# A five-stage decoder: place of the entry weights, clearing of padded tiles, and order of VectorE's work in the second cross attention

## What was changed

The second attention computes the entry weights in slot 10 instead of 12, before the output projection and the transposes of that slot, and turns the tokens in slot 8 instead of 11. VectorE takes the logits at the end of slot 10, subtracts their maxima in slot 11, and computes the shares in slot 12; the sums stay in slots 14 and 15. The zeros of kp, qp, v and kT come from an array of zeros in HBM over four DMAs, which SyncE issues after two of the attention's three signals; GpSimd's memsets, and the waits ahead of them, are gone. In the cross attention VectorE's statistics of the output rows come after the queries' bias, and for later rounds both sums come after them; the queries are normed between the two sums.

```diff
-    T_SLOT, W_SLOT, E_SLOT, C_SLOT = 11, 12, 16, 20
+    T_SLOT, W_SLOT, E_SLOT, C_SLOT = 8, 10, 16, 20
...
                 project(bu, u)
+            if b is not None and b + 1 < B and n == W_SLOT:
+                pe.wait_ge(ring_out, place[b + 1, "t", 0] + 1)
+                pe.wait_ge(pj_out, b * NU + n + FIRST_UNITS)
+                entry_weights(b + 1)
             bm, m = pair_behind(slot, 6)
             if bm is not None:
                 project_out(bm, m)
...
                 turn(e)
-            if b is not None and b + 1 < B and n == W_SLOT:
-                pe.wait_ge(ring_out, place[b + 1, "t", 0] + 1)
-                pe.wait_ge(pj_out, b * NU + n + FIRST_UNITS)
-                entry_weights(b + 1)
...
-            if b is not None and b + 1 < B and n == W_SLOT:
+            if b is not None and b + 1 < B and n == W_SLOT + 2:
                 entry_exps(b + 1)
...
             nc.vector.drain()
+
+        def entry_less_max():
             after(nc.vector.tensor_reduce(lmax, w4, AX_X, ALU.max))
...
-            if coming and n == W_SLOT:
-                entry_logits(b + 1)
             bu, u = unit_behind(slot, 0)
             if bu is not None:
                 bias_in(bu, u)
...
                 norm_in(bu, u)
+            if coming and n == W_SLOT:
+                entry_logits(b + 1)
             if coming and n == W_SLOT + 1:
+                entry_less_max()
+            if coming and n == W_SLOT + 2:
                 entry_shares(b + 1)
-            if coming and W_SLOT + 2 <= n < W_SLOT + 2 + HC:
-                entry_sums(b + 1, n - W_SLOT - 2)
+            if coming and W_SLOT + 4 <= n < W_SLOT + 4 + HC:
+                entry_sums(b + 1, n - W_SLOT - 4)
...
-            if slot == LAST - 3:
-
-                pool.wait_ge(ring_ps, place[B - 1, "u", LAST_TURNED] + 1)
-                pool.wait_ge(pj_ps, B * NU)
-            if slot - LAST in (-3, -2, -1, 0, 1):
+            if slot - LAST in (0, 1):
                 next(ahead)
...
             if b + 1 < B:
                 queries_in(b + 1)
-            sums(b, 0)
+            if b:
+                row_stats()
+            else:
+                sums(b, 0)
             if b + 1 < B:
                 queries_meansq(b + 1)
+            if b:
+                sums(b, 0)
+            if b + 1 < B:
+                queries_normed(b + 1)
             sums(b, 1)
             nc.vector.drain()
             nc.vector.reciprocal(rs, rs)
-            if b + 1 < B:
-                queries_normed(b + 1)
...
-        nc.gpsimd.memset(kp, 0.0)
-        nc.gpsimd.memset(qp, 0.0).then_inc(kp_cleared, 1)
-        yield
-        nc.gpsimd.memset(kT[:, 0:2], 0.0)
-        yield
-        nc.gpsimd.memset(kT[:, 2:4], 0.0).then_inc(cleared, 1)
-        yield
         root(kms, 1, krs, kssum, krq)
-        nc.gpsimd.memset(v, 0.0).then_inc(v_cleared, 1)
...
+    def clear(sp, zeros):
+
+        sp.dma_start(kp.rearrange("p t n -> p (t n)"), zeros[:, 0:NT * NH * 32]).then_inc(kp_cleared, 16)
+        sp.dma_start(qp.rearrange("p t n -> p (t n)"), zeros[:, 0:NT * NH * 32]).then_inc(kp_cleared, 16)
+        sp.dma_start(v, zeros[:, 0:B * H]).then_inc(v_cleared, 16)
+        sp.dma_start(kT.rearrange("p c n -> p (c n)"), zeros[:, 0:NQ * B * 4 * SC]).then_inc(cleared, 16)
...
                     load_xattn1(sp)
-                    for signal, count in used:
+                    for signal, count in used[0:2]:
                         sp.wait_ge(signal, count)
+                    e_clear(sp, d_in["zeros"])
+                    sp.wait_ge(*used[2])
                     load_gates(sp, 1)
...
+    z["zeros"] = np.zeros((P, 4 * B * 4 * SC), np.float32)
```

More of the change, by code:

```diff
@@ L2593, in scalar @@
         act.wait_ge(kt_ps, 1)
-        act.wait_ge(cleared, 1)
+        act.wait_ge(cleared, 16)
         for i in (0, 1):
@@ L2652, in values_in @@
             dve.wait_ge(v_ps, half + 1)
-            dve.wait_ge(v_cleared, 1)
+            dve.wait_ge(v_cleared, 16)
             for odd in range(2):
@@ L2692, in add_x, with row_stats @@
                                     ALU.add).then_inc(y_taken, 1)
+        def row_stats():
             nc.vector.drain()
@@ L2707, in vector @@
         dve.wait_ge(krq, 1)
-        dve.wait_ge(kp_cleared, 1)
+        dve.wait_ge(kp_cleared, 32)
         rms(kp, ks, krs, gk, kp_ready)
@@ L2714, in vector @@
         dve.wait_ge(kt_ps, 1)
-        dve.wait_ge(cleared, 1)
+        dve.wait_ge(cleared, 16)
         for i in (2, 3):
@@ L2781, in gpsimd @@
         norm_end(nc, g, r, mv, rstd, rows_of(g, B - 1, NT), NT).then_inc(normed, 1)
-    return Stage(tensor, scalar, vector, gpsimd), normed
+    def clear(sp, zeros):
[3 more added lines that the diff above has]
+        sp.dma_start(kT.rearrange("p c n -> p (c n)"), zeros[:, 0:NQ * B * 4 * SC]).then_inc(cleared, 16)
+    return Stage(tensor, scalar, vector, gpsimd), normed, clear
 class Shared:
@@ L3017, in _ @@
                     c.gpsimd(pool)
+        d_in = d
         def last_stages():
             d, used, d_rows, d_left = attn1(nc, g)
-            e, e_rows = xattn1(nc, g, d_rows, d_left)
+            e, e_rows, e_clear = xattn1(nc, g, d_rows, d_left)
             f, _, store = ffn(nc, g, "f_", 1, e_rows)
```

## The computation

```python
# second attention, per sequence of 256 tokens
q = apply_rope(rmsnorm(x @ Wq + bq, qn_w), pos)
w_cmp = softmax((x @ Wcmp + bcmp).reshape(B, 64, 4), axis=-1)      # weights of the entries
entries = einsum('bcr,bcrh->bch', w_cmp, x.reshape(B, 64, 4, 256))
ck = apply_rope(rmsnorm(entries @ Wk + bk, kn_w), block_ends)
cv = entries @ Wv + bv
# sparse part: softmax over the 8 best entries; local part: softmax over a band of 128 tokens
out = ((ctx_sparse + ctx_local) * 0.5) @ Wo + bo

# second cross attention (context of 64 tokens)
q = rms_norm(x @ Wq + bq, gq)
k = rms_norm(context @ Wk_img + bk_img, gk_img)
v = context @ Wv_img + bv_img
out = softmax(q k^T / 4) v @ Wo + bo       # per head
```

## The kernel as it stood

| what | value |
|---|---|
| time, median of 3 runs | 1715.15 us (1713.02 to 1718.06) |
| profiled execution: own time, span | 1715.92 us, 1714.1 us |
| TensorE (PE), VectorE (DVE) busy | 1552.1 us (91%), 1057.9 us (62%) |
| ScalarE (ACT), GpSimd (POOL) busy | 774.9 us (45%), 776.3 us (45%) |
| mean granted TensorE clock | 0.966 of full |
| HBM traffic | 74 GB/s over the span |
| DVE L2158, DVE L2162 at 1400.98 and 1401.67 us | 0.17 us, 0.35 us |
| PE L2423, eight matmuls, at 1461.94 us | 1.89 us |
| DVE L2677, one sum, at 1449.11 us | 1.21 us |
| POOL L2767, memset of v, at 1425.97 us | 0.95 us |
| first load of the next weights (SPq L2927), issued | 1400.53 us |

### One profiled run, no edit

How to read it: one execution, slowest core, us unless ns; L and a number is a source line. 1 busy time by engine, 2 the same in 40 slices (tenths; PEclk the granted TensorE clock), 3 DMA queues, 4 the chain that set the end, 5 groups by cost and what they waited for, 6 DMA issues and landing times. The chain is left out here.

```text
span 1714.1 us, 23674 instructions
## 1 busy us (share of the span) xinstructions
PE 1552.1 (91%) x7370; PEld 1128.9 (66%) x7370; DVE 1057.9 (62%) x2782; ACT 774.9 (45%) x1900; POOL 776.3 (45%) x908
## 2 busy tenths in 40 slices
PE   7989769999999999999986889989989988999998
PEld 6888547877777777647463556656656667854646
DVE  4798447777777776633314777777767765653331
ACT  3565357878778777310102444444444444321010
POOL 4996245656656665201013656656746662210101
PEclk9999979999999999999998999999999999899999
DMA  8443383322322330610022000000000021000000
GB/s 307 173 177 153 122 362 123 123 99 99 123 108 78 136 123 24 237 61 1 1 88 62 1 1 1 1 1 1 1 1 1 1 112 50 1 1 1 13 1 13
DMA packets 37196, 127.68 MB, mean 74 GB/s; under 512 B 6128, under 2 KB 22768, under 8 KB 24400
## 3 DMA queue, kind: packets, MB, share of 16 engines
q1 hardware_dynamic: 37072, 126.17, 19.6%
HBM read 104.14 MB, written 22.02 MB: 74 GB/s over the span
## 5 line engine op out<-in xcount | busy, mean ns | idle before, releaser
L126 POOL TENSOR_TENSOR x_and_work<-x_and_work 128x512 f32<-128x512 f32 (+1 forms) x22 | 23.5, 1069 | 414.2 <-DVE x_and_work L118 413.7
L1788 PE MATMUL ps<-big,x_and_work 128*128 128x512 f32 x384 | 187.6, 613 | 2.4 <-DVE big L2126 2.4
L804 ACT ACTIVATE x_and_work<-ps 128x512 f32<-128x512 f32 (+1 forms) x68 | 40.6, 597 | 237.4 <-PE ps L699 237.4
L1813 PE MATMUL ps<-consts,x_and_work 128*128 128x128 f32 x532 | 87.7, 289 | 59.3 <-POOL x_and_work L1770 23.2
L1600 POOL TENSOR_TENSOR x_and_work<-x_and_work 128x512 f32<-128x512 bf16 x64 | 74.0, 1156 | 141.5 <-DVE x_and_work L1643 141.5
L920 DVE TENSOR_TENSOR x_and_work<-ps,x_and_work 128x512 f32<-128x512 f32 (+1 forms) x66 | 45.6, 691 | 138.7 <-PE ps L705 137.9
L699 PE MATMUL ps<-x_and_work,side 128*128 128x512 f32 (+1 forms) x272 | 130.2, 601 | 0.0
L1813 PEld LDWEIGHTS ps<-consts,x_and_work 128*128 128x128 f32 x532 | 62.9, 146 | 101.3 <-POOL x_and_work L1770 42.8
L1216 PE MATMUL ps<-ring,xq 128*128 128x512 f32 x384 | 117.9, 438 | 11.5 <-issue 6.8
L705 PE MATMUL ps<-x_and_work,side 128*128 128x512 f32 (+1 forms) x272 | 128.2, 594 | 0.0
L734 PE MATMUL ps<-big,x_and_work 128*128 128x256 f32 (+1 forms) x544 | 125.5, 388 | 0.0
(11 more groups left out here) (331 smaller groups left out, 4119.0 us busy)
## 6 DMA issues: line engine op xcount, KB each, us to landing
ring<-blocks SPq DMA_DIRECT2D x48, 1024.0 KB, 4.9
blocks<-ring SPq DMA_DIRECT2D x20, 1024.0 KB, 3.9
wproj<-blocks SPq DMA_DIRECT2D x8, 1024.0 KB, 12.5
side<-in_f_wg SPq DMA_DIRECT2D x2, 2112.0 KB, 8.9
side<-in_f_wu SPq DMA_DIRECT2D x2, 2112.0 KB, 12.3
big<-in_b_wproj SPq DMA_DIRECT2D x1, 4096.0 KB, 29.1
big<-in_f_wd SPq DMA_DIRECT2D x2, 2048.0 KB, 13.8
big<-in_b_wq SPq DMA_DIRECT2D x1, 2048.0 KB, 13.0
```

Source lines behind the costliest of these rows:

```text
L1788: last = nc.tensor.matmul(ps[:, PJ_BANK[u % 2], :], xT[:, b % 2, c, t * P:(t + 1) * P], wt[:, c, cols], start=c == 0, stop=c == HC - 1)
L1813: last = nc.tensor.transpose(ps[:, BANK[n % 2], a * P:(a + 1) * P], tile, ident)
```

## Timing with the edit

Run time went down by 0.83%.

The changed kernel takes 1703.2 us (median of 4 runs, 1701.31 to 1704.15) against 1716.61 us before (median of 4 runs, 1713.02 to 1719.21): 13.4 us less, a ratio of 0.9917 with a 95% interval of 0.9901 to 0.9934. The profiled execution took 1703.38 us with a span of 1701.3 us, at a mean granted clock of 0.97.

A forecast was written before the change was run, and what follows sets the result against it. The prediction took a chain of short steps between engines, none full, as the bound, with stalls counting where TensorE idles. Memsets 6 us, entry weights 3 us and cross attention 1 us sum to 10 us: 1705 us, range 1698 to 1712.

The forecast's parts named there:

- The memsets: End of the second attention: without GpSimd's memsets, short VectorE operations give about 3.9 us, most of 1.85 us, and 0.95 us; together 6 us.
- The memset of v: Second attention: GpSimd's clearing of v stands on the chain of waits too, so removing it was counted at 0.95 us.
- The entry weights: Second attention, three batches: the new place takes away VectorE's wait for the weights; 1 us net per batch, 3 us.
- TensorE's miss of 1.74 us: Each of three batches: after VectorE's wait for the entry weights, TensorE misses 1.74 us behind GpSimd's rotation.
- VectorE's wait of 3.29 us: Each of three batches: VectorE waits 3.29 us because TensorE computes the entry weights last in its slot; the change removes it.
- the new wait for the PSUM bank: One slot after the entry weights: the projection must wait until VectorE has emptied the bank, roughly 1 us.
- The cross attention: Second cross attention: TensorE idles 1.73 us before the normed queries' transposes, behind two sums; reordering gains 1 us over three rounds.
- the variance steps: Cross attention, rounds after the first: these steps take the removed sum's place on the path, leaving about 0.3 us of gain.
- The opening claim: Stretches the change touches: no single engine is full; a chain of short steps from engine to engine sets the end.
- The way to the other side: Attention: TensorE loses 3 us per batch at the bank, the end stall moves to the transfers' landing; 1722 us; slower: 0.04.

## Looking back

### Why the prediction held, and which sizes were off

The forecast was 1705 us, 10 us less than before, made of three terms: 6 us for GpSimd's memsets, 3 us for the entry weights, 1 us for the cross attention. Measured were 1703.2 us, 13.4 us less than the 1716.6 us of the kernel before timed beside it. Two causes of nearly the same size made the gain. Without GpSimd's memsets the end of the attention took 6.1 us less. With TensorE computing the weights of the entries earlier, the 60 heads from the 2nd to the 62nd took 5.6 us less from trace to trace, and 6.8 us less on the mean of all traces.

**The memsets, forecast 6 us: right in mechanism and size.** While GpSimd wrote zeros, two VectorE scalings of 0.17 and 0.35 us took 2.17 and 2.45 us, TensorE idled 3.86 us behind them, and its next eight projections took 3.74 us at a granted clock of 0.52 instead of 1.99 us at 1.00. With the zeros by DMA the stretch from the 62nd to the 63rd of 64 heads fell from 14.99 to 9.32 us (5.7 us), and the one from the 64th head to the end of the attention by another 0.4 us. The memset of v, priced at 0.95 us, stood in the latter, so at most half of that price came back. With the memsets alone put back into the changed kernel, the stretch from the 62nd to the 63rd head took 14.88 us again, and the kernel 1711.2 us. With only the zeros changed, it took 9.32 us, and the kernel 1711.8 us against 1717.7 us before. "Without GpSimd's memsets I expect both VectorE operations at their short lengths" holds only in part: they take 0.39 and 0.72 us, and other GpSimd work overlaps them in the trace.

When the memsets were replaced by GpSimd subtractions of the same length, the stretch took 11.74 us, and both stretches together lost 3.5 us where the memsets lose 6.0 us. So the prediction's cause, the memset, is in good part the time that GpSimd is busy there with anything. What the memset costs beyond that, 2.5 us by these two runs, is uncertain in size, because the subtractions also waited for GpSimd's earlier work to drain and so came later.

The Trainium skill, "SBUF — State Buffer", section "Who interferes with whom", says that VectorE's scalar operations can enter a mode that uses the port pair shared with GpSimd, and that the engine that comes second is then blocked for the whole instruction. The trace of the kernel before agrees in the order: the first scaling began at 1404.61 us, 0.25 us after a GpSimd operation on tensors, and came second. It was held for longer than that one instruction of 0.61 us, through the two memsets behind it, and ended at 1406.78 us, 0.02 us after the second.

**The entry weights, forecast 1 us net for each of three sequences: the sign right, the size too small. This is the step that failed.** The sum took TensorE's miss of 1.74 us as the limit of what VectorE's wait of 3.29 us could give back, less about 1 us for the new wait for the PSUM bank. The new wait was sized well: the stretch in which it falls grew by 1.27 us. But the stretch behind it shrank by 2.50 us and the next by 1.17 us, so VectorE's late start had cost more than the one gap of TensorE that was counted. With the shares of the entries moved from slot 12 back to slot 13, the two stretches took 5.28 and 11.57 us, against 6.90 and 10.39 us: the gain of the third stretch was VectorE work moved into the second, and only their sum counts. The net is 2.4 to 2.7 us for each sequence in these three stretches, 7.5 us in all, against 3. With the entry part put back they took 28.46 us, as before the change (28.45). With only TensorE's order changed, and the old slots, they took 26.29 us against 26.05 us with everything: nearly all comes from computing the weights ahead of the products with the values, and next to nothing from the slots two sooner.

Of the 7.5 us, 1.9 us net were given back in the same stage, so that 5.6 us were left. Two losses, of 1.1 and 1.0 us in the first sequence, had granted clocks of 0.80 and 0.83 where the kernel before had 1.00; a third, of 1.1 us at the end of the second sequence, stands at the full clock in both. They are not all chance. The second of them took 10.24 to 10.41 us in all four traces of kernels with the whole entry part as changed, and 9.26 to 9.56 us in the three with the weights at their old place. Over all traces the 60 heads took 458.8 to 460.7 us in the three kernels with the weights at their old place, and 452.0 to 453.8 us in the five with the weights early, 453.3 us in the one that has only TensorE's order changed. The gain of this part is thus well clear of the spread.

**The cross attention, forecast 1 us over three rounds: too large by the traces, open by the times.** The stretch from the end of the attention to the first sum of the cross attention gained 0.43 to 0.44 us in every kernel with the new order, and nothing in the one without. The three later rounds gained 0.1 us together: TensorE's wait ahead of the queries' transposes went from 1.73 to 1.68 us in the second and from 1.95 to 2.13 us in the third. The forecast had 0.3 us left in each, after the variance steps that take the sum's place; in the traces nothing like that was left. The opening claim that no single engine is full in the stretches concerned fails in the last round, where TensorE was busy for 22.09 of 22.33 us and nothing could be gained by VectorE's order. The times of whole kernels say something else: with the zeros and the new order the kernel took 1706.6 us, with the zeros alone 1711.8 us, by the medians of nine runs each. The traces at hand do not show where these 5.2 us lie, so what the order is worth stays open.

**The way to the other side**, a loss of 3 us per batch at the bank and a wait for the zeros, did not come (and its price was added up too low: three times 3 us on 1715 us make 1724 us, not 1722 us). The bank cost 1.27 us, and kT's zeros landed some 17 us ahead of their use.

Not settled: which executions get which dips of the clock. The runs of one kernel spread over 3 to 15 us, as much as the parts are worth or more, and up to the 2nd head, where all kernels do the same work, the traces already lie up to 3.8 us apart. So the parts are sized here from stretches of the traces and not from the medians.

### What to carry to other kernels

A stall of one engine is worth what the steps behind it shift by, which can be more than one gap of TensorE: compare the starts of one repeated instruction across the stretch, in two traces. Look for GpSimd work beside short VectorE operations on a chain, memsets first; zeros that are known ahead can come by DMA. Where a result is awaited, first try to issue it sooner within its slot; here, moving it by whole slots brought a new wait for a bank and gained only 0.2 to 0.5 us more per sequence.

### What the runs showed of the hardware

- In these traces VectorE was not let in where a memset of GpSimd followed without a gap, and it was where a GpSimd operation on two tensors followed. A scaling that takes 0.17 us elsewhere began during such an operation with two memsets of 0.95 us behind it (in the kernel before, and again with the memsets put back), and took 2.17 us, to the end of the second memset. One that takes 0.35 us elsewhere began during another with a memset of 1.80 us behind it, and took 2.45 us, to 0.14 us after the memset. With the memsets gone, the first ended 0.02 us after the operation that it met, although GpSimd went on to the next without a gap. Against two GpSimd subtractions back to back, 1.82 us together, VectorE completed one scaling in 0.83 us and the next in 1.04 us.
- A lower granted clock need not cost anything. The stretch between heads 9 and 10 took 11.56 us at a clock of 0.70, and 11.57 us both at 0.85 and at 1.00: there TensorE was not the limit.
- In the cross attention it does cost. The second round took 18.92 us at a clock of 0.82 in the changed kernel, and 15.86 us at 1.00 in the kernel that differs only in computing the entry shares one slot later and whose code is the same there. This is seven times what the traces show for the reordering of that stage. Part of it was moved and not saved: that kernel had a dip in the stretch ahead of the cross attention, 16.85 us at 0.90 against 15.18 us at 1.00. From the 64th head to the fourth sum it was still 2.9 us faster (95.8 against 98.7 us). What decides it was not found.
